# A fused four-layer attention block: a new issue order and new filler matmuls, same instructions otherwise

## The edit

No instruction that computes a result changes, in kind or size or number. The four data tables that set the order are replaced: all of `TIMES` (where each item stands in the global order, and so which of the two shared banks each gets), `BIAS_ROWS` and `LOAD_AT` (the same for two early items and the weight loads), `LAGS` (the shifts of each engine) and `FILLS` (before which items fillers stand and how many). The numbers in `TIMES` run to 35240 where they ran to 23049, and the lags grow too.

The counts in `FILLS` add up to 786 in 149 entries before and 761 in 134 entries after. Up to `("scores", 1, 0)` they are 190 before and 232 after. From the first entry of an axial item on (`("axial_turn", 12)` before, `("axial_cols", 12)` after) they are 70 before and 46 after. In between they are 526 and 483.

```diff
 TIMES = {
...
     "proj": {...
-        3: [1808.82, 2483.06, 2663.84], 4: [3193.62, 3214.31, 3597.34], 5: [5371.46, 5378.54, 5523.81],
+        3: [2939.65, 3421.32, 3732.88], 4: [4378.12, 4506.61, 4970.54], 5: [8162.83, 8234.46, 8491.44],
...
     "scores": {...
-        4: [4467.89, 4493.42, 4530.54, 4642.79, 4642.94, 4722.72, 4771.81, 4777.52, 4916.91, 5021.19, 5236.65,
-             5445.52, 5535.38, 5550.81, 5760.51, 6177.61],
+        4: [6946.67, 6998.65, 6998.66, 7003.08, 7012.87, 7012.88, 7049.65, 7132.88, 8151.25, 8155.67, 8264.28,
+             8269.84, 8364.65, 8436.93, 8762.96, 8865.1],
...
 LAGS = {
-    "tensor": {"values": 74.766},
+    "tensor": {"values": -79.221},
...
-    "gpsimd": {"gn_rstd": 60.381, "gn_stats": 118.925, "max_parts": -20.474, "normalise": 58.037, "proj": 69.667,
-        "split1": 61.354, "split2": -42.888},
+    "gpsimd": {"gn_rstd": 155.193, "gn_stats": 195.791, "max_parts": 166.171, "normalise": 150.272, "proj": 241.352,
+        "split1": 122.953, "split2": 219.062},
...
 FILLS = {
-    ("gn_mean", 1): 24, ("proj", 0, "xr"): 20, ("proj", 0, "qk"): 15, ("proj", 0, "v"): 5, ("gn_mean", 2): 23,
-    ("proj", 1, "xr"): 11, ("proj", 1, "qk"): 11, ("scores", 0, 0): 12, ("scores", 0, 1): 2, ("scores", 0, 2): 2,
-    ("scores", 0, 3): 5, ("maxrows", 0, 0): 5, ("scores", 0, 4): 11, ("scores", 0, 5): 3, ("scores", 0, 6): 16,
-    ("scores", 0, 7): 4, ("exp", 0, 0): 2, ("exp", 0, 1): 15, ("exp", 0, 2): 4, ("scores", 1, 0): 3,
+    ("gn_mean", 0): 17, ("gn_mean", 1): 24, ("proj", 0, "xr"): 22, ("proj", 0, "qk"): 14, ("proj", 0, "v"): 5,
+    ("gn_mean", 2): 15, ("proj", 1, "xr"): 23, ("proj", 1, "qk"): 14, ("scores", 0, 1): 2, ("scores", 0, 2): 16,
+    ("scores", 0, 3): 4, ("gn_mean", 3): 9, ("maxrows", 0, 0): 21, ("scores", 0, 4): 2, ("scores", 0, 5): 4,
+    ("scores", 0, 6): 24, ("scores", 0, 7): 4, ("exp", 0, 0): 1, ("exp", 0, 1): 6, ("maxrows", 0, 1): 2,
+    ("exp", 0, 2): 3, ("scores", 1, 0): 3, ("scores", 1, 1): 3, ("proj", 2, "v"): 3, ("scores", 1, 2): 4,
...
```

More of the change, by code:

```diff
@@ L226 @@
 TIMES = {
[L227 to L238, removed]
@@ L239 @@
-    "proj": {0: [-29.97, 20.58, 61.94], 1: [384.01, 401.4, 650.81], 2: [1139.39, 1241.43, 1336.11],
[11 rows of a table removed]
-    "scores": {0: [408.82, 626, 685.34, 757.76, 1007.03, 1031.71, 1038.52, 1039.49],
[15 rows of a table removed]
-    "max_parts": {0: [836.02, 1093.08], 1: [1427.22, 2018.38], 2: [2510.9, 3260.95], 3: [4046.43, 4697.04],
-        4: [4882.38, 6264.74], 5: [7330.43, 8870.83], 6: [9765.49, 10976.33], 7: [11680.39, 12489.24],
-        8: [13199.93, 13822.11], 9: [15019.13, 15363.71], 10: [17136.75, 17674.53], 11: [18018.95, 18788.48]},
@@ L270 @@
[L270 to L273, removed]
[15 rows of a table removed]
-    "values": {0: [1494.06, 1771.44], 1: [3144.8, 3263.09], 2: [4006.72, 4636.3], 3: [5576.76, 6087.6],
[4 rows of a table removed]
@@ L294 @@
-    "normalise": {0: [1629.47, 1782.4], 1: [3363.48, 3363.49], 2: [4149.17, 4851.93], 3: [5699.43, 6144.4],
[4 rows of a table removed]
-    "turn_back": {0: [1923], 1: [3620.01], 2: [4892.88], 3: [6395.39], 4: [7837.88, 8924.22], 5: [9514.41, 10937.1],
-        6: [11938.87, 12249.32], 7: [13275.34, 14393.69], 8: [15892.33, 16285.11], 9: [17432.54, 17688.51],
-        10: [18356.51, 18929.48], 11: [20272.13, 20743.87]},
-    "out": {0: [2079.14], 1: [3903.69], 2: [5065.78], 3: [6629.67], 4: [8956.63], 5: [10939.55], 6: [12604.08],
-        7: [14691.08], 8: [16393.57], 9: [17729.5], 10: [19000.67], 11: [20980.02]},
@@ L304 @@
-    "v_middle": {8: [12558.67], 9: [13926.62], 10: [17119.68], 11: [17822.73]},
-    "v_store": {12: [19451.68], 13: [19742.68], 14: [22010.67], 15: [22115.11]},
-    "v_columns": {12: [19538.58], 13: [21060.72], 14: [22199.9], 15: [22291.69]},
-    "axial_scores": {12: [19371.89], 13: [19759.84], 14: [21000.74], 15: [22099.7]},
-    "axial_turn": {12: [19835.32], 13: [21023.13], 14: [22100.19], 15: [22292.34]},
-    "axial_rows": {12: [20155.3], 13: [21074.44], 14: [22301.71], 15: [22640.35]},
@@ L310 @@
-    "axial_cols": {12: [20304.28], 13: [21386.78], 14: [22446.39], 15: [22791]},
-    "axial_out": {12: [22260.4], 13: [22260.54], 14: [22879.06], 15: [23048.55]},
-}
-BIAS_ROWS = (-469.35, -436.13)
-LOAD_AT = (834.87, 1080.92, 1099.04, 1471.81, 3663.84, 2123.95, 5787.73, 15364.94)
+    "gn_stats": {0: [-840.85], 1: [-219.46], 2: [266.37], 3: [481.39], 4: [3106.56], 5: [6119.28], 6: [9267.36],
+        7: [12313.96], 8: [15753.87], 9: [18399.16], 10: [20521.33], 11: [22703.99], 12: [25110.89], 13: [27339.73],
+        14: [29872.79], 15: [32465.2]},
@@ new lines @@
+    "gn_mean": {0: [-540.62], 1: [-17.11], 2: [446.82], 3: [998.65], 4: [3247.05], 5: [6438.91], 6: [9617.08],
+        7: [13329.13], 8: [16719.34], 9: [19729.3], 10: [21885.73], 11: [23238.81], 12: [26949.73], 13: [27853.16],
+        14: [30478.35], 15: [32635.98]},
+    "gn_rstd": {0: [-109.82], 1: [310.53], 2: [1053.54], 3: [1366.03], 4: [3350.63], 5: [6814.92], 6: [9871.11],
+        7: [14503.54], 8: [17614.09], 9: [19954.47], 10: [22315.76], 11: [23591.76], 12: [27301.71], 13: [28519.58],
+        14: [30579.78], 15: [32803.7]},
@@ new lines @@
+    "gn_apply": {0: [-100.41], 1: [417.81], 2: [1166.91], 3: [1622.05], 4: [3959.9], 5: [6971.32], 6: [9969.54],
+        7: [14845.89], 8: [17744.78], 9: [20076.83], 10: [22391.44], 11: [23851.38], 12: [28193.63], 13: [29173.32],
+        14: [31312.67], 15: [33031.27]},
+    "proj": {0: [6.78, 172.35, 336.48], 1: [477.92, 654.43, 684.05], 2: [1603.15, 2112.87, 2112.88],
[11 rows of a table added]
+    "scores": {0: [749.33, 788.97, 914.55, 969.93, 1227.92, 1294.64, 1385.63, 1398.72],
[15 rows of a table added]
+    "max_parts": {0: [1196.08, 1588.08], 1: [2311.3, 3002.8], 2: [3422.21, 4436.78], 3: [5358.41, 7244.68],
+        4: [7312.33, 8941.35], 5: [10970.39, 12984.95], 6: [15488.28, 16498.6], 7: [18736.6, 20214.32],
+        8: [21497.47, 21922.7], 9: [22656.31, 23401.11], 10: [26353.92, 27068.31], 11: [27776.99, 28661.08]},
@@ new lines @@
+    "maxrows": {0: [1196.94, 1652.8], 1: [2703.31, 3115.46], 2: [4227.92, 4438.58], 3: [6431.5, 7256.86],
+        4: [8090.15, 9611.7], 5: [11642.8, 13880.22], 6: [15646.71, 17179.52], 7: [19057.86, 20621.16],
+        8: [21700.26, 22283.86], 9: [22921.4, 23764.73], 10: [26825.19, 27123.86], 11: [28243.21, 29845.63]},
+    "exp": {0: [1491.86, 1575.45, 1685.39, 1932.88, 2236.14, 2251.01, 2363.51, 2383.78],
[15 rows of a table added]
+    "values": {0: [2423.48, 2829.8], 1: [4460.88, 4597.69], 2: [6033.46, 7188.09], 3: [9393.8, 9607.8],
[4 rows of a table added]
@@ new lines @@
+    "normalise": {0: [2566.69, 2919.2], 1: [4559.57, 4669.05], 2: [6254.33, 7641.58], 3: [9436.83, 9733],
[4 rows of a table added]
+    "turn_back": {0: [3018.16], 1: [4988.48], 2: [8224.35], 3: [9892.92], 4: [10930.06, 14089.14],
+        5: [15609.02, 17107.63], 6: [19075.01, 20149.92], 7: [22074.28, 22462.66], 8: [24364.95, 24429.9],
+        9: [26600.08, 27094.37], 10: [28802.38, 29045.84], 11: [31941.71, 32125.63]},
+    "out": {0: [3065.04], 1: [5376.72], 2: [8291.79], 3: [10193.16], 4: [14422.58], 5: [17943.75], 6: [20302.56],
+        7: [22604.04], 8: [24833.87], 9: [27098.94], 10: [29138.64], 11: [32399.57]},
@@ new lines @@
+    "v_middle": {8: [20895.71], 9: [22060.28], 10: [26494.73], 11: [26751.49]},
+    "v_store": {12: [29558.5], 13: [30762.09], 14: [33900.63], 15: [34116.04]},
+    "v_columns": {12: [30137.7], 13: [32967.98], 14: [34078.28], 15: [34264]},
+    "axial_scores": {12: [29959.99], 13: [30401.95], 14: [32454.73], 15: [33988.87]},
+    "axial_turn": {12: [30456.54], 13: [32594.41], 14: [34034.56], 15: [34249.74]},
+    "axial_rows": {12: [31347.5], 13: [32681.25], 14: [34330.04], 15: [34678.62]},
+    "axial_cols": {12: [31417.6], 13: [32995.2], 14: [34503.62], 15: [34681.18]},
@@ L318 @@
+    "axial_out": {12: [34064.38], 13: [34214.25], 14: [34760.03], 15: [35239.67]},
+}
+BIAS_ROWS = (-493.68, -458.23)
+LOAD_AT = (848.4, 1323.53, 1235.42, 2560.07, 3827.54, 2553.47, 5919.06, 16803.17)
 LAGS = {
-    "tensor": {"values": 74.766},
-    "vector": {"axial_cols": 201.99, "axial_out": 297.466, "axial_scores": 3.553, "axial_turn": -173.253,
-        "exp": -16.874, "gn_apply": -55.937, "gn_mean": 3.553, "gn_stats": -37.424, "normalise": -48.912,
-        "out": -10.483, "proj": -23.899, "scores": -14.572, "split1": 14.93, "turn_back": -42.537},
@@ L323 @@
-    "scalar": {"axial_rows": 34.893, "axial_scores": 156.316, "axial_turn": 31.172, "bias_rows": -58.879,
-        "exp": 31.441, "gn_apply": 54.531, "gn_stats": -220.607, "maxrows": 3.091, "out": -28.603, "proj": 34.537,
-        "split1": -74.066, "split2": -141.955},
-    "gpsimd": {"gn_rstd": 60.381, "gn_stats": 118.925, "max_parts": -20.474, "normalise": 58.037, "proj": 69.667,
-        "split1": 61.354, "split2": -42.888},
-    "sync": {"axial_out": 131.47, "load": -183.225, "split1": 250.694, "split2": 250.694, "v_columns": -290.269,
```

(69 more changed lines are left out.)

## The program it belongs to

```python
x = x + _L0_conv_ref(_gn(x), ...)   # 8 heads, relative-position bias, softmax over 256 tokens
x = x + _L1_conv_ref(_gn(x), ...)   # 16 heads of 16, rotary embedding, softmax over 256 tokens
x = x + _L2_conv_ref(_gn(x), ...)   # 16 heads of 16, chunks of 64 or 128 tokens see chunk i-1 and i
x = x + _L3_conv_ref(_gn(x), ...)   # one head of 256, along rows and along columns of the image
...
def _gn(v, G=32, eps=1e-05):
    g = v.reshape(B_, H_, W_, G, C_ // G)
    m = jnp.mean(g, axis=(1, 2, 4), keepdims=True)
    s = jnp.var(g, axis=(1, 2, 4), keepdims=True)
    return ((g - m) / jnp.sqrt(s + eps)).reshape(v.shape)
...
# heart of layers 0 to 2
sim = jnp.einsum('bhnd,bhmd->bhnm', q, k)
attn = jax.nn.softmax(sim * scale, axis=-1)
out = jnp.einsum('bhnm,bhmd->bhnd', attn, v)
```

## Where the time went without the edit

| what | value |
|---|---|
| time, median of 3 runs | 300.19 us (298.66 to 300.48) |
| the profiled execution's own time | 300.8 us |
| its span in the profile | 298.9 us |
| TensorE matmuls busy | 289.2 us, 97% of the span, 3224 instructions |
| VectorE busy | 212.1 us, 71% |
| ScalarE busy | 153.7 us, 51% |
| GpSimd busy | 105.4 us, 35% |
| DMA | 28.34 MB moved, 95 GB/s on average |
| granted TensorE clock | 1.00 in every stretch of 30 us |

### Profiler output for the unedited kernel

The page is one execution under the profiler, slowest core; times in us unless marked ns, Lnnn a source line. Parts: engine busy times, 40 slices in busy tenths (PEclk is TensorE's granted clock), DMA queues, the critical chain, the costliest instruction groups (busy, mean ns, idle before and its releaser), DMA issues.

```text
span 298.9 us, 8361 instructions
## 1 busy us (share of the span) xinstructions
PE 289.2 (97%) x3224; PEld 231.1 (77%) x3224; DVE 212.1 (71%) x476; ACT 153.7 (51%) x279; POOL 105.4 (35%) x213
## 2 busy tenths in 40 slices
PE   8988999999999999999999999999999999999995
PEld 5877776867778777677777777788878899898994
DVE  4676998998997679658868847784788646654631
ACT  3322272747244863863766677667626564624120
POOL 7432121287216823943942414244442300210000
PEclk9999999999999999999999999999999999999999
DMA  3539541149500510330331615634460021001322
GB/s 116 181 86 284 172 142 44 46 89 300 120 5 7 169 40 1 104 114 0 109 107 36 172 46 160 197 96 122 122 165 5 2 71 66 10 0 37 105 72 70
DMA packets 32303, 28.34 MB, mean 95 GB/s; under 512 B 4280, under 2 KB 30816, under 8 KB 32264
## 3 DMA queue, kind: packets, MB, share of 16 engines
q1 hardware_dynamic: 31176, 27.31, 31.4%
q10 hardware_dynamic: 1088, 0.49, 0.6%
HBM read 8.68 MB, written 2.12 MB: 36 GB/s over the span
## 4 chain that ended last, share of the span: by engine, by line
PE 85%; DVE 4%; POOL 4%; issue 3%; DMA 1%; ACTq 1%; ACT 1%; SPq 0%; POOLq 0%
PE m_ps L1321 13%; PE o_ps L1262 10%; PE o_ps L1423 9%; PE t_ps L1390 7%; PE m_ps L1328 7%; PE s_ps L1349 6%; PE m_ps L1445 5%; PE m_ps L1457 4%; PE s_ps L1358 3%; PE t_ps L1395 3%; PE m_ps L1483 2%; PE m_ps L1474 2%; PE s_ps L1345 2%; POOL swapped L860 2%; DMA k_st<-low 1%
## 5 line engine op out<-in xcount | busy, mean ns | idle before, releaser
L983 ACT ACTIVATE prob<-t_ps,lift 128x512 f32<-128x512 f32 x128 | 83.1, 683 | 53.9 <-DVE t_ps L1143 22.8
L1135 DVE TENSOR_REDUCE neg_max<-s_ps 128x2 f32<-128x512 f32 x96 | 62.4, 682 | 13.6 <-PE s_ps L1349 13.2
L1262 PE MATMUL o_ps<-idle_bf 128*128 128x104 bf16 x786 | 62.0, 212 | 0.2 <-DVE o_turned L1150 0.2
L1262 PEld LDWEIGHTS o_ps<-idle_bf 128*128 128x128 bf16 x786 | 49.9, 100 | 8.1 <-issue 1.6
L1321 PE MATMUL m_ps<-xn,w_sb 128*128 128x256 f32 x192 | 45.6, 384 | 0.0
L1321 PEld LDWEIGHTS m_ps<-xn,w_sb 128*128 128x128 f32 x192 | 35.0, 190 | 4.8 <-DVE bias_kq L1111 0.4
L854 POOL TENSOR_TENSOR o_pair<-o_turned,inv_sum 128x128 f32<-128x128 f32 x40 | 16.0, 402 | 57.1 <-DVE inv_sum L1152 56.7
L1349 PE MATMUL s_ps<-k_st,q_st 96*128 96x256 bf16 x192 | 35.0, 273 | 0.7 <-DMA k_st<-low 0.4
L1390 PE MATMUL t_ps<-q_st,k_st 98*128 98x256 bf16 x192 | 34.8, 273 | 0.6 <-ACT prob L983 0.4
L1423 PE MATMUL o_ps<-prob,v_sb 128*32 128x256 f32 (+2 forms) x768 | 35.2, 312 | 0.1
L1423 PEld LDWEIGHTS o_ps<-prob,v_sb 128*32 128x32 f32 x768 | 18.1, 109 | 10.4 <-issue 4.8
(11 more groups left out here) (116 smaller groups left out, 445.0 us busy)
## 6 DMA issues: line engine op xcount, KB each, us to landing
q_st<-high SPq DMA_DIRECT2D x24, 128.0 KB
k_st<-high SPq DMA_DIRECT2D x24, 128.0 KB, 2.4
w_sb<-in_w SPq DMA_DIRECT2D x3, 768.0 KB, 4.6
q_st<-mid SPq DMA_DIRECT2D x16, 128.0 KB
k_st<-mid SPq DMA_DIRECT2D x16, 128.0 KB, 2.4
bias_kq<-bias_dram SPq DMA_DIRECT2D x1, 1536.0 KB, 8.2
x_in<-in_x SPq DMA_DIRECT2D x4, 256.0 KB, 3.5
q_st<-low SPq DMA_DIRECT2D x8, 128.0 KB
```

What stands on the lines that cost most here:

```text
L983: nc.scalar.activation(prob[(n - 1) % NPROB][:], t_ps[(n - 1) % 2][:, :], ACT.Exp, scale=SCALE, bias=lift[:]).then_inc(exp_done, 1)
L1135: v.tensor_reduce(out=neg_max[turn_of(u) % 2][:, :, j if la == 0 else head(j)], in_=s_ps[(n - 1) % 2][:, :].rearrange("p (q k) -> p q k", ...
L1262: mm(o_ps[(quad - 1) % 2][:, 512 - FILL_COLS:512], idle_bf[:], idle_bf[:, 0:FILL_COLS], start=False, stop=True, skip_group_check=True)
```

## Forecast, written ahead of the run

TensorE was taken to bound the kernel, together with waits on its chain. Fillers, minus 1.2 us, and half the start's added fillers falling into open waits, minus 1.0, made about 2.2 us less: 298.0 us, 8 in 10 between 292.5 and 302.5.

## On the chip

Run time went down by 1.2%.

| | before | with the change |
|---|---|---|
| time, median of 6 runs each | 299.45 us (298.02 to 301.23) | 295.92 us (295.47 to 296.36) |
| profiled execution, own time / span | 300.8 / 298.9 us | 296.36 / 294.6 us |
| TensorE matmuls busy | 289.2 us | 285.5 us |
| VectorE, ScalarE, GpSimd busy | 212.1, 153.7, 105.4 us | 211.0, 152.8, 105.7 us |

The ratio is 0.9879 with a 95% interval of 0.984 to 0.9918, so the new order is 1.2% faster; the medians are 3.5 us apart. Three of the six times of before lie at 300.2 to 301.2 us and three at 298.0 to 298.7, so their median falls between two groups; against the lower group's middle one, 298.66 us, the new kernel gains 2.7 us.

The account below looks back on a forecast made before the run.

Parts of the forecast that it names:

- the three cases: Whole kernel's time against before: faster by over 1% 0.40, within 1% 0.38, slower by over 1% 0.22.
- Fillers as the order's account of its waits: On TensorE, fillers stand where matmuls would wait; 25 fewer at 47.5 ns each give minus 1.2 us.
- The start: 42 fillers more, plus 2.0 us, half of it given back: Up to the second image's first scores: added fillers cost 2.0 us, half falling into waits already open, minus 1.0 us.
- The middle, minus 2.0 us: Between the second image's first scores and the first axial item: fillers from 526 to 483, minus 2.0 us.
- the end, minus 1.1 us: From the first axial item on: fillers from 70 to 46, minus 1.1 us.
- The clock needs no term: Over the whole kernel, TensorE's clock adds nothing: granted at 1.00 even where 30 us held only 19 fillers.
- The way to the other side: Layer 1: TensorE behind one more rotary pair for four images, 4 x 2.5 us less 5, about 304 us; slower case 0.22.

Follow-up runs that it names:

- the first experiments: Four kernels: the kernel before with the new start, 297.45 us; new kernel with old start, 297.67; before plus 17 fillers, 299.29; new start without fillers, 298.01.
- the new kernel with the old start: New kernel with bias matmuls ahead of the group mean, no fillers in front, bias copies before the second image's squares: 297.67 us, ratio 0.9926.
- the last two: New order up to the end of layer 0, old order behind, 294.37 us; old order with new start up to there, new order behind, 300.25 us.

## Review

### Why the prediction was right in direction, and where it was short

The forecast was 298.0 us (292.5 to 302.5), with faster by over 1% as the likeliest of the three cases at 0.40. Measured were 295.92 us, 1.2% under 299.45 (0.8 to 1.6%, so that it is over 1% isn't certain). The range and the direction held; the gain was put at 2.2 us and is 3.5 us, and its parts were placed wrongly. That the total came near is luck.

**The main cause.** The new order shortens the part up to the end of layer 0. Put in alone, with the old order behind it, it brought the kernel to 294.37 us, more than the whole change. The new order behind that point works against it: alone, with the old order and the new start ahead (the first image's group mean ahead of the bias matmuls, behind 17 fillers), it gave 300.25 us where old order and new start give 297.45. Cut at points with the same work ahead, the new order won 3.5 us up to the end of layer 0, lost 3.3 in layer 1 and the first half of layer 2, and won 1.1 behind that. The new order up to the end of layer 0 has the ratio 0.9824 alone, and the new start alone 0.9956; what is between comes from the items of layer 0 and of layer 1's first image, which the two orders mix differently. One projection of the second image (eight matmuls, 1.05 us) moved ahead of the first score, behind a wait of TensorE. From there on VectorE has 74 us of work in 86.4 us, and TensorE's matmuls other than fillers 74.3; VectorE waited 8.8 us for scores there and waits 3.5 in the new kernel. That these are what makes the part shorter is read from the traces and wasn't isolated by a run.

**A part of the 3.5 us is not the order of the body at all.** The 31 runs of the kernel before that were taken with the first experiments fall into two groups, 19 with a median of 298.25 us and 12 at 300.35 us and more; all six runs of the new kernel lie within 0.9 us. By the medians, which come from different series, the 3.5 us are 1.5 of the new order behind the start (297.45 to 295.92), 0.8 of the new start against the lower group (298.25 to 297.45), and 1.2 from the lower group's 298.25 to the 299.45 that the six runs of before gave, three of them in the upper group. This split is an estimate.

**Fillers as the order's account of its waits.** The prediction priced the change in fillers, place by place. This held in direction, but not at the places that it took. Cut where both orders have done the same work, 52 fillers fewer (502, of which 17 are those of the new start, to 450) went with 3.5 us less, 49 more with 3.3 us more, 39 fewer with 1.1 us less. At 47.5 ns each the fillers alone are 2.5 us less, 2.3 us more and 1.9 us less; in the first two parts the open waits moved the same way, and in the last some filler time came back as other time. The chain of waits showed them as 9.5% of the span, which was the right row to start from.

**The start: 42 fillers more, plus 2.0 us, half of it given back.** This step failed, and in its sign. At the first scores of the second image TensorE was at 35.2 us before and at 32.1 us with the change. Most of these 3.1 us are the late rate of that one execution: with the old order, 17 fillers in front and the rate up at once it was at 33.5, so without these fillers' 0.7 us at about 32.7, an estimate, and the change is worth some 0.6 us. The first 10 us were shortened by order, since the group mean on which the first image depends no longer waits behind the bias matmuls: the table of places has it at -540 and those at -494, where it had -232 and -469, and the prediction didn't read that. Nor did the added fillers cost time behind the new start: 25 more of them than in the kernel with the new start alone, and the second image's first scores came at 32.1 us against 32.4.

**The middle, minus 2.0 us, and the end, minus 1.1 us.** From the second image's first scores to the first axial scores the kernel before took 204.3 us and the new one 203.1 us, about 1.3 us less with 43 fillers fewer; from there to the last matmul 56.0 us in both, with 24 fewer. Thus neither term was met. The middle hid two large terms of opposite sign.

**The clock needs no term.** In the steady part that was right: granted at 1.00 in every stretch, in the new kernel with 9 fillers in 30 us too (150 to 180 us). In the first 12 us it was wrong. The profiled execution of before ran its bias matmuls in 3.58 us, and one of the new kernel with the old start ran them in 1.88. Some 2.5 of the 4.3 us between the two profiled spans (298.9 less 294.6) is this accident, an estimate: the 19 runs of the lower group have a median span of 296.4 us, and the first score comes 2.5 us later in the profile of before than the old order has it with the rate up at once. A difference of two profiles is not the difference of two kernels.

**The way to the other side,** one more pair of rotary passes of GpSimd in the way for each image of layer 1, was put at 304 us; its own terms (10 us less 5, on 298.0) give 303. GpSimd's share of the chain stayed at 4%. But the new order did lose 3.3 us in the part that holds layer 1, so this was the right place to be wary of.

### What to carry to other kernels

Compare two issue orders at points ahead of which both have done the same work on all engines, and put the better half of each together: here that gave 294.37 us where the two whole orders gave 299.45 and 295.92. Look at the single times before their median: where they form two groups, a median between the two stands for neither. Waits filled with idle matmuls don't show as waits, so count the fillers by part. When a start differs between two profiles, compare the durations of identical instructions first, and only then their order.

### What the runs showed of the hardware that was not expected

The point at which TensorE comes to its full rate differs between executions that begin with the same instructions on it. The 40 first fillers took 3.67 us, 92 ns each, in the kernel before and in the new one. Behind them the bias matmuls (32 rows by 8 columns, 512 columns moved, four passes) took 3.58 us in one profile and 1.88 us in the seven others of this study, one of which (the new kernel with the old start) had nothing but the same 42 fillers ahead of them. Over 31 runs of the kernel before, taken with the first four experiments, 19 lay between 297.48 and 299.37 us and 12 between 300.35 and 301.06 us, none between; of 13 more, taken with the last two, 9 lay at 297.91 to 299.16 and 4 at 300.37 to 301.23. The profile with the late rate belongs to a run of 300.8 us; that all the runs of the upper group came up late is likely and not shown.

The Trainium skill, TensorE: Matmul & The Clock Gate, section "What's actually happening", says that the array starts throttled, that activity releases it, and that the point of the transition varies by 500 ns either way from run to run. By that alone, as an estimate from the page's figure, the point moves by up to 1 us, and since the slower rate does half the work, the runs of one kernel would differ by about 0.5 us. The traces agree that it varies, but one case is some 7 us late (about 12 us against 5 us), which fits a gap of 2.5 us between the medians of the two groups.
